# A two-pass slot-attention and state-space block: exponentials one batch ahead, combine product one batch behind, weights' parts on GpSimd

## The diff under test

- The exponentials, their row and column maxima, and the logits move one batch ahead: step i handles them for batch i+2, before it was i+1. The dispatch product stays with batch i+1 and now reads what the step before left.
- The combine product and the update of x move one batch behind: step i does them for batch i-1. Pass 2 gets one more step at its end.
- The two f16 parts of the combine weights are both made by GpSimd, as one copy and one subtraction of 128x1024, and one DMA transpose turns both. Before, ScalarE made the high part (`E_ch`) and VectorE the low one (`E_cl`).
- The sums of the combine weights come out of the combine product itself, from a column of ones in `proch`, in place of ScalarE's accumulator.
- VectorE normalises all four slot tiles in one instruction; before, ScalarE did two of them.
- The gate silu(z) is made from tanh(z/2): one ScalarE activation and one VectorE instruction in place of an exponential, a copy, an addition, a reciprocal and a product.
- PSUM is dealt anew, in part to other holders: the combine output and the first hidden tile share a bank, the last hidden tile and the projection another, the slots, the turned slots, the turned tokens and two hidden tiles two more, and the mixer's products use the banks of the logits by slot.

Removed code is shown above; of the diff mostly the new lines stand here.

```diff
+        E_cp = sb("E_cp", [P, 2, 2, TT, SLOTS], F16)
...
+        E_cT = sb("E_cT", [P, 2, 2, TT, ST, P], F16, ffn)
...
+        bankA = psum("bankA", [P, 512])
+        bankS = psum("bankS", [P, 2, 512])
+        bankP = psum("bankP", [P, 512])
...
+        slot_ps = bankS[:, :, 0:2 * SC].rearrange("p a (s c) -> p a s c", c=SC)
+        out_bank = bankA[:, 0:TT * SC].rearrange("p (t c) -> p t c", c=SC)
...
-        FFN2 = dict(first=-4, loop_from=2, loop_to=NB - 4, last=NB - 1)
+        FFN2 = dict(first=-4, loop_from=2, loop_to=NB - 4, last=NB)
...
+            return (bankA[:, :], bankS[:, 0, :], bankS[:, 1, :], bankP[:, :])[k]
...
+            def transpose_weights(base, n):
+                if base + n > 1:
+                    sp.wait_ge(out_ps, base + n - 1)
+                sp.wait_ge(Ecl_s, base + n + 1)
+                sp.dma_start_transpose(E_cT[:, n % 2, :, :, :, :].rearrange("p a t s n -> p (a t s) n"),
+                                       E_cp[:, n % 2, :, :, :].rearrange("p a t s -> p (a t s)")).then_inc(EcT_s[n % 2], 16)
...
             def xn_parts(base, i, par, has):
+                nxt = 1 - par
+                if has(2):
+                    pool.wait_ge(Ec_s[TT - 1], i + (base + 3))
                     if has(0):
+                        pool.wait_ge(EcT_s[par], turned(base, i, par))
+                if has(3):
+                    pool.wait_ge(xn_s, i + (base + 4))
+                    if has(1):
+                        pool.wait_ge(slots_ps, i + (base + 2))
+                    pool.tensor_tensor(xnh[:, nxt, :, 0:D], xn[:, :, :],
                                        zero[:, :].unsqueeze(2).to_broadcast([P, TT, D]), ALU.add).then_inc(xnh_s, 1)
+                    pool.wait_ge(xnh_s, i + (base + 4))
+                    pool.tensor_tensor(xnl[:, nxt, :, :], xn[:, :, :], xnh[:, nxt, :, 0:D], ALU.subtract)\
                         .then_inc(xnp_s, 1)
+            def combine_parts(base, i, par, has):
+                if has(2):
+                    pool.tensor_copy(E_cp[:, par, 0, :, :], E_c[:, :, :]).then_inc(Ech_s, 1)
+                    pool.wait_ge(Ech_s, i + (base + 3))
+                    pool.tensor_tensor(E_cp[:, par, 1, :, :], E_c[:, :, :], E_cp[:, par, 0, :, :], ALU.subtract)\
+                        .then_inc(Ecl_s, 1)
...
+            def combine_weights(base, i, has):
+                act.wait_ge(nrmax_s, i + (base + 3))
+                if has(1):
+                    act.wait_ge(Ecl_s, i + (base + 2))
                 for t in range(TT):
+                    act.activation(E_c[:, t, :], bankL[:, t, :], ACT.Exp, bias=nrowmax[:, t:t + 1]).then_inc(Ec_s[t], 1)
...
+            def exps_and_copies(base, i, has):
+                if has(2):
+                    if has(1):
+                        act.wait_ge(slots_ps, i + (base + 2))
                     for t in range(TT):
+                        act.wait_ge(Ld_ps[t], i + (base + 3))
                         e = act.activation(E_dh[:, t, :], bankL[:, t, :], ACT.Exp)
                     e.then_inc(Edh_s, 1)
+                if has(1):
+                    act.wait_ge(sT_ps, i + (base + 2))
+                    act.activation(sTh[:, :], bankS[:, 0, :], ACT.Copy).then_inc(sTh_s, 1)
+                if has(2):
+                    if has(1):
+                        act.wait_ge(Edl_s, i + (base + 2))
+                    for t in range(TT):
+                        act.activation(E_d[:, t, :], bankL[:, t, :], ACT.Exp).then_inc(Ed_s[t], 1)
                 if has(0):
                     act.wait_ge(proc_ps, i + (base + 1))
+                    act.activation(proch[:, :, 0:D], bankP[:, :].rearrange("p (s d) -> p s d", d=D), ACT.Copy)\
                        .then_inc(proch_s, 1)
...
-                        act.wait_ge(e1_s, i - 2)
-                    act.activation(sig[:, :, :], uz[:, :, 1, :], ACT.Exp, scale=-1.0).then_inc(e_s, 1)
-                    act.activation(z[:, :, bass.ds(i - 2, 1), :].rearrange("p h o c -> p h (o c)"), uz[:, :, 1, :],
-                                   ACT.Copy).then_inc(zc_s, 1)
+                        act.wait_ge(z_s, i - 2)
+                    act.activation(sig[:, :, :], uz[:, :, 1, :], ACT.Tanh, scale=0.5).then_inc(tanh_s, 1)
...
+            def mixer_inputs(i):
+                uz = bankT[:, 1, :].rearrange("p (h r c) -> p h r c", h=2, r=2)
+                dve.wait_ge(uh_s, i - 2)
+                dve.wait_ge(tanh_s, i - 2)
+                dve.tensor_tensor(u_part(1, i - 3), uz[:, :, 0, :], u_part(0, i - 3), ALU.subtract).then_inc(u_s, 1)
+                dve.scalar_tensor_tensor(out=z[:, :, bass.ds(i - 3, 1), :].rearrange("p h o c -> p h (o c)"),
+                                         in0=sig[:, :, :], scalar=1.0, in1=uz[:, :, 1, :],
+                                         op0=ALU.add, op1=ALU.mult).then_inc(z_s, 1)
+            def update_x(base, i):
+                dve.wait_ge(out_ps, i + base)
+                dve.reciprocal(rrow[:, :], out_bank[:, :, D]).then_inc(rrow_s, 1)
+                dve.wait_ge(rrow_s, i + base)
+                dve.tensor_scalar(hrrow[:, :], rrow[:, :], cscale[:, 0:1], None, ALU.mult).then_inc(hrrow_s, 1)
+                dve.wait_ge(hrrow_s, i + base)
+                for t in range(TT):
+                    n = (i - 1) * TT + t
+                    e = dve.scalar_tensor_tensor(out=tile(n), in0=out_bank[:, t, 0:D].unsqueeze(1),
+                                                 scalar=hrrow[:, t:t + 1], in1=tile(n), op0=ALU.mult, op1=ALU.add)
+                e.then_inc(x_s, 1)
...
+                if has(-1):
+                    dve.wait_ge(proch_s, i + base)
+                    dve.tensor_tensor(procl[:, :, :], bankP[:, :].rearrange("p (s d) -> p s d", d=D),
+                                      proch[:, :, 0:D], ALU.subtract).then_inc(proc_s, 1)
+                if has(3):
+                    variance(base, i, nxt)
+                if first and has(-3):
+                    mixer_inputs(i)
+                if has(3):
+                    dve.wait_ge(scale_s, i + (base + 4))
+                    if has(2):
+                        dve.wait_ge(xnp_s, i + (base + 3))
+                        dve.wait_ge(xT_ps, i + (base + 3))
+                    for t in range(TT):
+                        e = dve.tensor_scalar(xn[:, t, 0:D].unsqueeze(1), tile((i + 3) * TT + t),
+                                              mean_var[:, nxt, t, 0:1], scale_x[:, nxt, t:t + 1],
+                                              ALU.subtract, ALU.mult)
+                    e.then_inc(xn_s, 1)
+                if has(2):
+                    dve.wait_ge(L_ps, i + (base + 3))
+                    dve.reduce_max(rowmax[:, :], bankL[:, :, :], AX).then_inc(rmax_s, 1)
+                    dve.wait_ge(rmax_s, i + (base + 3))
+                    dve.tensor_scalar(nrowmax[:, :], rowmax[:, :], -1.0, SHIFT, ALU.mult, ALU.add).then_inc(nrmax_s, 1)
+                if first and i_is(i, 1):
+                    in_scale()
+                if has(-1):
+                    update_x(base, i)
+                if first and has(-1):
+                    dve.wait_ge(x_s, i)
+                if has(2):
+                    dve.wait_ge(LT_ps, i + (base + 3))
+                    dve.reduce_max(colmax[:, :], LT, AX).then_inc(cmax_s, 1)
+                    dve.wait_ge(cmax_s, i + (base + 3))
+                    for k, slack in enumerate((ROUND, -ROUND)):
+                        e = dve.tensor_scalar(ncm[:, k, :], colmax[:, :], -1.0 - slack, SHIFT, ALU.mult, ALU.add)
+                    e.then_inc(ncm_s, 1)
+                    dve.wait_ge(ncm_s, i + (base + 3))
+                    dve.tensor_tensor(ncolmax[:, :], ncm[:, 0, :], ncm[:, 1, :], ALU.min).then_inc(ncmax_s, 1)
+                if has(1):
+                    dve.wait_ge(slots_ps, i + (base + 2))
+                    dve.reciprocal(rslot[:, :, :], slot_ps[:, :, :, D]).then_inc(rslot_s, 1)
+                    dve.wait_ge(rslot_s, i + (base + 2))
+                    dve.tensor_tensor(slots_n[:, :, :].rearrange("p (a s) d -> p a s d", a=2), slot_ps[:, :, :, 0:D],
+                                      rslot[:, :, :].unsqueeze(3).to_broadcast([P, 2, 2, D]), ALU.mult)\
+                       .then_inc(slots_s, 1)
+                if first and has(-1):
+                    mixer_stats(i)
                     dve.wait_ge(mbn_s, i)
                 if has(1):
+                    dve.wait_ge(sTh_s, i + (base + 2))
+                    dve.tensor_tensor(sTl[:, :], bankS[:, 0, :], sTh[:, :].bitcast(F32), ALU.subtract).then_inc(sT_s, 1)
+                if first and has(-1):
+                    mixer_variance(i, nxt, has)
+                if has(2):
+                    if has(1):
+                        dve.wait_ge(slots_ps, i + (base + 2))
                     for t in range(TT):
+                        dve.wait_ge(Ed_s[t], i + (base + 3))
```

(144 more changed lines are left out.)

560 lines of the change are left out of this document (145 added, 415 removed).

## The program it belongs to

```python
def slot_ffn(x, gamma_x, gamma_slot, slot_embeds, w1, w2):     # x: 32 x 256 x 128
    xn = rms_norm(x, gamma_x)
    se = rms_norm(slot_embeds, gamma_slot)                     # 512 slots x 128
    logits = einsum('bsd,etd->bset', xn, se)                   # 256 x 512 per batch
    dispatch = softmax(logits, axis=1)                         # over the tokens
    slots = einsum('bsd,bset->betd', xn, dispatch)
    processed = gelu(slots @ w1) @ w2                          # 128 -> 512 -> 128
    combine = softmax(logits.reshape(b, s, e * t), axis=-1)    # over the slots
    return einsum('bnd,bsn->bsd', processed, combine)

def mixer(x, ...):
    xz = layernorm(x) @ in_w.T + in_b
    x_proj, z = split(xz)
    y = causal_convolution(x_proj, kernel_from(A_log, B_param, C_param, log_dt)) * silu(z)
    return clip(y @ out_w.T + out_b + x, -10, 10)

x = x + 0.5 * slot_ffn(layernorm(x), ...)
x = x + mixer(layernorm(x), ...)
x = x + 0.5 * slot_ffn(layernorm(x), ...)
```

## Where the time went without the edit

| | |
|---|---|
| measured, median of 3 | 1040.25 us |
| the profiled execution's own time | 1038.51 us |
| its span in the trace | 1036.7 us |
| PE busy | 928.3 us (90%) |
| PE weight loads busy | 835.9 us (81%) |
| DVE (VectorE) busy | 847.6 us (82%) |
| ACT (ScalarE) busy | 809.4 us (78%) |
| POOL (GpSimd) busy | 391.5 us (38%) |

### One profiled run, no edit

The page is one execution under the profiler, slowest core; times in us unless marked ns, Lnnn a source line. Parts: engine busy times, 40 slices in busy tenths (PEclk is TensorE's granted clock), DMA queues, the critical chain, the costliest instruction groups (busy, mean ns, idle before and its releaser), DMA issues.

```text
span 1036.7 us, 24591 instructions
## 1 busy us (share of the span) xinstructions
PE 928.3 (90%) x8853; PEld 835.9 (81%) x8853; DVE 847.6 (82%) x2155; ACT 809.4 (78%) x1422; POOL 391.5 (38%) x501
## 2 busy tenths in 40 slices
PE   3979999999999999999867699999999999999997
PEld 3778888888888888888766588888888888888886
DVE  6879999899999999988750888888888888888863
ACT  5758888898888888888742388888888888888885
POOL 4754324423423432432220633344443334444210
PEclk9989999999999999999988799999999999999999
DMA  8202223223101111111387012122221112222212
GB/s 198 58 21 50 54 68 81 61 61 81 40 21 40 40 30 30 40 33 29 81 215 195 21 36 49 40 51 51 51 51 43 44 40 51 51 51 51 48 39 52
DMA packets 188996, 60.75 MB, mean 59 GB/s; under 512 B 137504, under 2 KB 188832, under 8 KB 188960
## 3 DMA queue, kind: packets, MB, share of 16 engines
q1 hardware_dynamic: 188528, 60.14, 24.4%
q10 hardware_dynamic: 432, 0.13, 0.1%
HBM read 22.31 MB, written 4.39 MB: 26 GB/s over the span
## 4 chain that ended last, share of the span: by engine, by line
PE 44%; ACT 29%; DVE 10%; issue 10%; DVEq 0%; ACTq 0%; POOL 0%
ACT L640 7%; ACT E_c L640 6%; ACT E_dh L647 5%; PE bankH L318 5%; PE bankH L320 4%; PE bankH L319 4%; PE bankH L1165 4%; DVE u L934 4%; ACT proch L651 3%; PE bankM L1067 3%; PE bankM L996 3%; PE bankT L1047 3%; DVE procl L897 2%; ACT sig L683 2%; PE bankH L1205 2%
## 5 line engine op out<-in xcount | busy, mean ns | idle before, releaser
L1205 PE MATMUL bankH<-w2s,hT 128*128 128x128 f32 x2048 | 275.4, 278 | 0.0
L1205 PEld LDWEIGHTS bankH<-w2s,hT 128*128 128x128 f32 x2048 | 248.3, 192 | 0.4
L518 POOL TENSOR_TENSOR scale_x<-floor_var,mhalf 128x2 f32<-128x2 f32 x64 | 45.0, 703 | 467.2 <-DVE floor_var L914 467.1
L633 ACT ACTIVATE hT<-bankH 128x512 f32<-128x512 f32 x192 | 114.8, 598 | 50.1 <-PE bankH L320 37.3
L897 DVE TENSOR_TENSOR procl<-bankH,proch 128x512 f16<-128x512 f32 x64 | 44.2, 691 | 95.5 <-ACT proch L651 95.4
L953 DVE SCALAR_TENSOR_TENSOR E_cl<-E_c,E_ch 128x1024 f16<-128x1024 f32 x64 | 94.9, 1483 | 0.0
L640 ACT ACTIVATE E_c<-bankL,nrowmax 128x512 f32<-128x512 f32 x128 | 86.8, 683 | 8.0 <-DVE nrowmax L828 7.2
L665 ACT ACTIVATE slots_n<-bankH,rslot 128x128 f32<-128x128 f32 x128 | 40.1, 364 | 62.0 <-DVE rslot L942 62.0
L1165 PE MATMUL bankH<-xnh,E_dh 128*128 128x129 f16 x512 | 66.9, 227 | 22.8 <-DVE procl L897 18.9
L318 PE MATMUL bankH<-sTh,w1h 128*128 128x512 f32 x192 | 80.6, 420 | 4.1 <-DVE sTl L956 3.8
L902 DVE TENSOR_TENSOR E_dl<-E_d,E_dh 128x512 f16<-128x512 f32 x128 | 82.2, 683 | 1.9 <-ACT E_d L655 1.9
(11 more groups left out here) (286 smaller groups left out, 2842.3 us busy)
## 6 DMA issues: line engine op xcount, KB each, us to landing
toep_early<-resp_dram SPq DMA_DIRECT2D x20, 512.0 KB, 4.7
toep_late<-resp_dram SPq DMA_DIRECT2D x12, 512.0 KB, 7.1
x<-in_L_attn_x SPq DMA_DIRECT2D x8, 512.0 KB, 7.2
out_x<-x SPq DMA_DIRECT2D x32, 128.0 KB, 2.1
E_cTh<-E_ch SPq DMA_TRANSPOSE x64, 2.7
E_cTl<-E_cl SPq DMA_TRANSPOSE x64, 2.8
raw_w<-in_L_ffn_w SPq DMA_DIRECT2D x2, 256.0 KB, 6.1
raw_se<-in_L_ffn_slot_embeds SPq DMA_DIRECT2D x1, 256.0 KB, 6.1
```

The costliest lines, as they stand in the source:

```text
L633: act.activation(hT[:, k, :], h_bank(k), ACT.Gelu).then_inc(gelu_s[k], 1)
L1205: e = pe.matmul(bankH[:, 1, s * D:(s + 1) * D], hT[:, k, s * P:(s + 1) * P], w2s[:, k, :], start=(k == 0 and s == 0), stop=(k == HT - 1), ...
```

## Expected

Once the change opened the dependency ring within a batch, TensorE was to bound both passes. Gains of 32 x 2.0 + 32 x 1.4 = 109 us, less about 9 given back: 1040 - 109 + 9 = 940 us, range 900 to 990.

## On the chip

Run time went up by 6.7%.

The changed kernel takes 1108.58 us (median of 4, 1108.02 to 1113.12) against 1040.05 us; the ratio is 1.0667, 95% interval 1.0643 to 1.0692. It is 6.7% slower, where 940 us was forecast. Its profiled execution has a span of 1106.2 us.

What follows compares the result with a forecast made beforehand.

Steps and rivals of the forecast that it cites:

- the ring of the step: Within one batch, exponentials, dispatch, normalised slots, hidden layer and GELU follow each other, so no engine is full.
- The change opens that ring: Dispatch product reads what the step before made; steps were expected to fall to about 13.0 us (pass 1) and 12.7 (pass 2).
- The steps before, 15.0 and 14.1 us: Time per batch in the old kernel, read as 16 batches of pass 1 and 17 of pass 2 in 240 us.
- VectorE near 10.9 us a step in pass 1: Estimated VectorE time after losing a reciprocal and the low part, some 2.7 us less than 13.79.
- TensorE as the bound at 13.0 and 12.7 us: TensorE's unchanged work, weight loads busy 12.62 and 12.22 us, was to set the steps of pass 1 and pass 2.
- 64 and 45: Forecast gains in us: 32 x 2.0 in pass 1 and 32 x 1.4 in pass 2, together 109 us.
- GpSimd 4.9 us more a step: GpSimd's added copy and subtraction, 4.9 us on top of 5.39, about 10.3 us, under the step.
- The rival: GpSimd becomes the bound: two instructions cost 12.6 us, step about 17 us, some 1130 us in all; chance of slower 0.09.
- Nine microseconds for filling and draining: About 9 us given back in the extra step and in longer filling and draining of the pipeline.

## Review

### Why the prediction was wrong

The forecast was 940 us: the change opens the ring of the step, lightens VectorE and ScalarE, and leaves TensorE as the bound at 13.0 us a step in pass 1 and 12.7 in pass 2. Measured were 1108.6 us and steps of 15.1 and 15.45 us.

**The main cause: the new order closes another loop, and GpSimd's new work stretches it.** In the changed kernel a step runs through the low part of the dispatch weights (E_dl), in pass 2 the mixer's part of x, and the split of the tokens on VectorE, then the rest of TensorE's hidden layer, whose last tile needs the PSUM bank that VectorE must first have read for the low part of the projection (procl); behind it on TensorE the logits; then the row and column maxima on VectorE, the subtraction of the column maximum on TensorE, the exponentials on ScalarE, and E_dl again. Nothing of the next step's softmax can start before this one's exponentials have read the one pair of banks that hold the logits. The kernel before began a step with the logits; the change put the hidden layer, with two waits for VectorE inside it (for the split tokens and for procl), in front of them. Two things were varied, each alone and both together: the order, and GpSimd's two instructions for the f16 parts of the combine weights ("the parts").

| | hidden layer first (the change) | logits first, tokens turned early, xn later |
|---|---|---|
| GpSimd's parts whole | 1108.6 us | 1070.2 us |
| parts cut to 8 of 512 columns | 1075.7 us | 989.4 us |

The order is worth 38 us with the parts whole and 86 us with the parts cut, with the same instructions in each step but for one small one, and the parts are worth 33 and 81 us; both together are worth 119 us, more than the sum of the two alone. The place of the logits by itself is worth the most: in a kernel with the tokens turned early, xn later and whole parts, the logits behind the hidden layer made it 1175.7 us and ahead of it 1070.2 us, with the pair of E_dl at 3.2 us in pass 2 of both. The logits first in the changed kernel with nothing else moved was not tried. The kernels with the parts cut leave that work out.

**GpSimd's share.** With the parts cut and nothing else changed, the changed kernel went from 1108.6 to 1075.7 us: 33 of the 68.5 us that it had lost. The steps of pass 2 became 0.6 us shorter, and E_dl's two subtractions together 0.57 us. GpSimd itself never was the bound: it was busy 49% of the span, and waited for others in every step. What counts is where its 3.2 us meet VectorE's subtraction of two tiles that both lie in SBUF. That pair of instructions takes 1.28 us alone, 2.36 us where it was met in part, 3.21 us where it was met in whole. Where it took 3.21 us the pair starts 0.09 us behind GpSimd's 2.15 us subtraction and ends 1.15 us behind its end, so the first of the two waited it out. Subtractions with one operand in PSUM kept their 0.69 us. By the Trainium skill, "SBUF — State Buffer", section "Who interferes with whom", a VectorE instruction with two SBUF inputs contends with a GpSimd instruction that reads SBUF, over ports that are an exclusive lock, and tensor_reduce never contends on trn2. The trace agrees with the first (3.21 us against 1.28). The row maximum kept its 1.21 to 1.23 us beside GpSimd's products, too, but it reads PSUM, so that no run here tests the second.

**Point by point.**

- "The change opens that ring, because the dispatch product reads what the step before made": this is the step that failed. The dispatch product did move off the chain. But the logits, maxima and exponentials of a batch, now behind the hidden layer and its waits for VectorE, became a loop that must go round once a step: 15.1 and 15.45 us in place of 13.0 and 12.7. A loop is opened only if nothing in it waits for the step's own end, and that was not followed through the new list of waits.
- The steps before, 15.0 and 14.1 us, from which the gains were counted: the updates of x give 15.33 and 13.95 us, so pass 2 had less to lose than the sum took off.
- VectorE near 10.9 us a step in pass 1: it was busy 193.5 us in 240, which is 12.2 us a step, against 14.0 before. That is 1.8 us less, where 2.7 was forecast (and 13.79 less 2.7 is 11.1, not 10.9). In pass 2 it was 11.7 us, against 11.8 before, although 1.73 us for the low part of the combine weights (E_cl) had left it: E_dl went from 682 to 970 ns and xn from 535 to 703 ns each, and all four slot tiles are normalised there. The removed rows were priced, the stretched ones were not.
- TensorE as the bound at 13.0 and 12.7 us, from the busy time of its weight loads: it never came to that. In the changed kernel its loads waited 1.8 us of 15.1 in pass 1 and 3.2 of 15.45 in pass 2, against 1.5 of 15.33 and 0.9 of 13.95 before. The best order that was run, with the parts cut, stood at 14.3 and 13.3 us, of which the loads waited 0.9 us in each pass. That leaves 13.4 us outside the waits in pass 1, more than the forecast bound. In pass 2 it leaves 12.4 us, where the kernel before had 13.05 with the same 8853 matmuls; the change took 0.65 us a step off there that was not waiting, and why was not looked into.
- What would have been left of the forecast with the loop open and the parts for nothing: that run's 989.4 us are 49 us over 940. By its trace pass 1 gained 41 us and pass 2 26, where 64 and 45 were forecast, and filling and the way between the passes cost 20 us, where 9 were.
- GpSimd 4.9 us more a step: it was 3.2 us (1.04 us for the copy, 2.13 us for the subtraction). The bound on its own time was right, and it was the wrong question. The rival, GpSimd as the bound at 17 us a step and 1130 us, had the sign right and the mechanism wrong, and its sum does not close: 5.39 + 12.6 is 18 us, and steps of 17 us in both passes would make 1040 + 32 x 2.0 + 32 x 2.9 = 1197 us. This work alone, put into the old order, costs 148 us (1187.6 against 1039.5), with steps of 17.0 us, which is the rival's figure by luck: not because GpSimd was full, but because it met E_dl each time and TensorE waited 2.0 us a step for E_dl.
- Nine microseconds for filling and draining: they were 42. The first update of x came 27.5 us later. GpSimd's setup (gains and impulse response, 38.6 to 45.9 and 54.5 to 69.2 us of the span) now stands ahead of the scale that the next tokens need, and the parts stand ahead of the setup; without 14.7 us of it the first update came 6.7 us earlier and the kernel took 1099.9 us. The parts cut alone brought it 5.5 us forward. The way from pass 1 to pass 2 took 14.9 us more. About one step for a pipeline that is deeper at both ends would explain it, but that is argued, and at most in part so: with the logits first and the parts cut, at the same depth, the way took only 7.0 us more than before, and the first update came 12.5 us later and not 27.5.

**What shortening links of the loop taught.** Turning the tokens early took 23.7 us off the changed kernel; with the parts cut and the variance put ahead of procl as well it took 1073.8 us, 1.9 us less than cutting the parts alone. VectorE's wait for GpSimd's scale fell from 0.95 to 0.34 us a step, and 0.8 us of VectorE waiting for the logits came in its place, while TensorE went on waiting 1.9 us for procl. The early turn together with a later xn, the logits still behind the hidden layer, made it 1175.7 us. As long as TensorE and VectorE wait for each other within a step, the place of one instruction in a queue can be worth more than its length.

What stays open: whether any place for the parts on GpSimd is free of E_dl. With the logits first and the parts whole the kernel took 1070.2 us, with the parts cut 989.4. Of these 81 us, 55 are in pass 2, where E_dl met the parts in each step, and could hang on that; 18 are in pass 1, where E_dl kept its 0.68 us, and have another cause that was not found. How the gate by tanh and the sums out of the product do alone wasn't tried either.

### What to carry to other kernels

Before counting what a change takes off an engine, write down the loop that must go round once a step in the new order, wait by wait, PSUM banks and queue positions included; its length, and not the busiest engine, is the step. Work given to GpSimd costs VectorE by what runs beside it: look which of VectorE's instructions have both inputs in SBUF and when they run. And before forecasting that the busiest engine will become the bound, add up how long it now waits in a step: in pass 2 that was 0.9 us, where the forecast took off 1.4, and whatever is to be won beyond it needs a reason of its own.

### What the runs showed of the hardware

- A GpSimd instruction and VectorE's subtraction of two SBUF tiles took turns as wholes: 1.28 us became 3.21 us for the pair beside a GpSimd subtraction of 2.15 us, and where VectorE's began 0.12 us before GpSimd's, GpSimd's took 2.54 us. Even VectorE's nrowmax of 128x2 grew from 151 ns to 352 and 454 ns where GpSimd was at work.
- Two VectorE instructions (tensor_scalar of x by two columns of scalars, 128x128) took 0.59 us where GpSimd was idle and up to 1.48 us beside its elementwise work.
- Changing between the GELU and the exponential costs one table load of 1.28 us on ScalarE; in about 100 of the changed kernel's 123 loads the next activation starts 0.01 or 0.02 us behind its end. The tanh brought no load of its own: 61 and 62 loads before the exponential and the GELU, against 62 and 64 in the kernel before.
